# A tile's buffer is given back when its rows are weighted, with the scatter's row numbers kept in a buffer of their own

## What was changed

Row numbers of a tile are copied from `xg` to `o_dst`, a new ring of six columns, by VectorE right behind its write of `o_sb`. The scatter reads them there. The load of tile j waits for the weighting of tile j-6 (`o_ok`), which is the last reader of `xg`, in place of the landed scatter of tile j-6.

```diff
         o_sb = sb("o_sb", [P, RING, C])
+        o_dst = sb("o_dst", [P, RING], I32)
...
             def load_tile(t):
                 row = first_row(t)
                 if not (isinstance(t.j, int) and t.j < RING):
-                    sp.wait_ge(SCAT_C[t.u % 2], 16 * (t.before - RING // 2 + 1))
+                    sp.wait_ge(S["o_ok"], t.j - RING + 1)
                 sp.dma_start(xg[:, t.u, :], xrows[bass.ds(row, P), :]).then_inc(XG_IN[t.u], 16)
...
                 pool.wait_ge(S["o_ok"], t.j + 1)
                 alone()
-                g.indirect_dma_start(out, bass.IndirectOffsetOnAxis(xg[:, t.u, COL_DST:COL_DST + 1].bitcast(I32), 0),
+                g.indirect_dma_start(out, bass.IndirectOffsetOnAxis(o_dst[:, t.u:t.u + 1], 0),
                                      o_sb[:, t.u, :], None, compute_op=ALU.add).then_inc(SCAT_C[t.u % 2], 16)
...
                         dve.wait_ge(SCAT_C[pr.g], 16 * (pr.before + 1 - RING // 2))
                     v.scalar_tensor_tensor(o_sb[:, pr.u, :], B_PR[pr.g][:, 0:C], inv_pr[:, bass.ds(e_pr, 1)],
                                            bpr_s[:, bass.ds(e_pr, 1), :].rearrange("p e c -> p (e c)"), ALU.mult, ALU.add).then_inc(S["os_ok"], 1)
+                    v.tensor_copy(o_dst[:, pr.u:pr.u + 1], xg[:, pr.u, COL_DST:COL_DST + 1].bitcast(I32))
```

## What the kernel has to compute

```python
logits = x @ Wr + br
probs = jax.nn.softmax(logits, axis=-1)
topk_w, topk_i = jax.lax.top_k(probs, TOPK)
topk_w = topk_w / jnp.sum(topk_w, axis=-1, keepdims=True)
out = jnp.zeros_like(x)
for e in range(N_EXPERTS):
    w = jnp.sum(jnp.where(topk_i == e, topk_w, 0.0), axis=-1)
    he = jax.nn.gelu(x @ Wfc[e] + bfc[e], approximate=True) @ Wproj[e] + bproj[e]
    out = out + w[:, None] * he
```

## Where the time went without the edit

| | before |
|---|---|
| time, median of 3 runs (lowest to highest) | 334.01 us (330.66 to 337.69) |
| the profiled execution's own time | 331.12 us |
| its span | 329.3 us |
| TensorE matmul busy | 290.0 us (88%) |
| VectorE busy | 237.1 us (72%) |
| ScalarE busy | 215.7 us (65%) |
| GpSimd busy | 139.9 us (42%) |
| scatter onto `out` (L592), 39 of them, on GpSimd | 68.6 us, 1758 ns each |
| VectorE idle before L1176, for ScalarE's L772 | 37.3 us |
| load of a tile (L438), 39 of 97.0 KB, issue to landing | 2.0 us |
| chain that ended last: PE / DMA / DVE / issue | 38% / 18% / 17% / 10% |
| in it: scatter onto `out` / load of a tile | 11% / 3% |

### One profiled run, no edit

The page is one execution under the profiler, slowest core; times in us unless marked ns, Lnnn a source line. Parts: engine busy times, 40 slices in busy tenths (PEclk is TensorE's granted clock), DMA queues, the critical chain, the costliest instruction groups (busy, mean ns, idle before and its releaser), DMA issues.

```text
span 329.3 us, 9811 instructions
## 1 busy us (share of the span) xinstructions
PE 290.0 (88%) x2949; PEld 257.8 (78%) x2950; DVE 237.1 (72%) x754; ACT 215.7 (65%) x473; POOL 139.9 (42%) x152
## 2 busy tenths in 40 slices
PE   8988999999999999998787597997898999989930
PEld 6768787787978787886686596996897999979920
DVE  2247887878787888989789465776575887867830
ACT  2368686868769686864885264775685787768610
POOL 5000040554436271727375624325345454544451
PEclk9999999999999999999999697999999999999995
DMA  7983527164453726012313623233424334343231
GB/s 186 339 263 126 215 75 242 46 215 123 142 193 76 259 50 237 25 39 55 104 51 57 142 49 51 46 40 48 72 36 58 50 60 60 48 72 48 38 36 12
DMA packets 25131, 33.62 MB, mean 102 GB/s; under 512 B 3088, under 2 KB 22324, under 8 KB 24084
## 3 DMA queue, kind: packets, MB, share of 16 engines
q1 hardware_dynamic: 17956, 26.33, 26.6%
q0 software_dynamic: 7152, 7.02, 14.5%
HBM read 23.16 MB, written 10.17 MB: 101 GB/s over the span
## 4 chain that ended last, share of the span: by engine, by line
PE 38%; DMA 18%; DVE 17%; issue 10%; ACT 5%; SPq 4%; POOL 3%; POOLq 2%; DVEq 2%; ACTq 0%
DMA out<-o_sb,early 11%; PE ps L1438 9%; PE ps L1221 6%; PE ps L1448 6%; PE ps L1222 5%; DMA raw<-w_ffn 4%; PE ps L1376 3%; DMA early<-xrows 3%; DVE st L802 2%; POOL h_sb L560 2%; DVE raw L939 2%; ACT raw L772 1%; PE ps L1399 1%; PE ps L1400 1%; PE ps L1355 1%
## 5 line engine op out<-in xcount | busy, mean ns | idle before, releaser
L592 POOL DMA_INDIRECT out<-o_sb,early x39 | 68.6, 1758 | 77.7 <-DVE o_sb L1164 39.8
L1438 PE MATMUL ps<-xt_sb,raw 128*128 128x128 f16 x1170 | 74.5, 223 | 3.0 <-DVE raw L939 3.0
L1438 PEld LDWEIGHTS ps<-xt_sb,raw 128*128 128x128 f16 x1170 | 69.4, 100 | 3.6 <-ACT xt_sb L611 1.8
L1176 DVE SCALAR_TENSOR_TENSOR raw<-raw,g_sc 128x512 f16<-128x512 f32 x78 | 44.7, 614 | 37.3 <-ACT raw L772 37.3
L1448 PE MATMUL ps<-w_hi,raw 128*128 x468 | 63.3, 250 | 2.2 <-DVE raw L1176 2.2
L767 ACT ACTIVATE raw<-ps,inv_fc 128x512 f32<-128x512 f32 x78 | 41.2, 577 | 32.7 <-PE ps L1438 31.7
L1448 PE MATMUL ps<-w_lo,raw 128*128 x234 | 58.2, 249 | 0.0
L772 ACT ACTIVATE raw<-raw,g_sc 128x512 f16<-128x512 f32 x78 | 43.5, 610 | 0.0
L1448 PEld LDWEIGHTS ps<-w_hi,raw 128*128 128x128 f16 x468 | 39.6, 99 | 4.4 <-issue 2.5
L542 POOL DMA_INDIRECT xrows<-pay,dst x32 | 33.7, 1054 | 12.7 <-issue 12.7
L611 ACT ACTIVATE xt_sb<-ps 128x384 f16<-128x384 f16 x78 | 25.0, 373 | 15.8 <-PE ps L1307 15.8
(11 more groups left out here) (219 smaller groups left out, 560.4 us busy)
## 6 DMA issues: line engine op xcount, KB each, us to landing
raw<-w_ffn SPq DMA_DIRECT2D x8, 1344.0 KB, 7.0
early<-xrows SPq DMA_DIRECT2D x39, 97.0 KB, 2.0
raw<-w_ffn SPq DMA_DIRECT2D x8, 384.0 KB, 4.7
xcm<-x_cm SPq DMA_DIRECT2D x8, 192.0 KB, 4.4
xtm<-x_tm SPq DMA_DIRECT2D x8, 192.0 KB, 4.4
out<-t SPq DMA_DIRECT2D x8, 192.0 KB, 2.0
xrows<-padb SPq DMA_DIRECT2D x15, 97.0 KB, 3.2
bpr_s<-b_pr SPq DMA_DIRECT2D x1, 768.0 KB, 6.9
```

The source lines that it names most:

```text
L592: g.indirect_dma_start(out, bass.IndirectOffsetOnAxis(xg[:, t.u, COL_DST:COL_DST + 1].bitcast(I32), 0), o_sb[:, t.u, :], None, compute_op= ...
L1176: v.scalar_tensor_tensor(g_lo[:, fc.g, a:b, :], g_sb[:, fc.g, a:b, :], g_sc[:, bass.ds(e_fc, 1)], g_hi[:, fc.g, a:b, :], ALU.mult, ALU.sub ...
L1438: last = mm(bank(B_FC[fc.g][h], P, b - a, P)[:, f - a, :], w[:, fc.g, at + f * P:at + (f + 1) * P], xt_sb[:, fc.g, x, :], start=i == 0, st ...
```

## Measured

New time over old: 0.972, so faster.

The changed kernel took 323.14 us (median of 4 runs, 322.29 to 323.32), the kernel before 333.13 us beside it (median of 4 runs, 330.66 to 337.69). The execution of the kernel before at 337.69 us fell in a slower state and is left out of the ratio; the other three have a median of 332.25 us. The ratio is 0.972, with a 95% interval of 0.968 to 0.976: faster. The two profiled executions took 331.12 and 323.32 us, with spans of 329.3 and 321.5 us, 7.8 us apart.

The account below looks back on a forecast made before the run. The prediction took the last stage to be meant to be bound by TensorE, held up by loads waiting for landed scatters: 334.0 - 8.7 (stage) + 0.3 (copy) = 325.6 us, 8 times in 10 between 320.5 and 330.5 us.

Parts of the forecast that it names:

- TensorE's pace of 3.33 us a tile: Last stage, 39 expert tiles: the set-up is meant to be bound by TensorE at 3.33 us a tile.
- seven waits of TensorE's turning: Last stage: the turning waited 12.4 us for loads, seven times; one wait stays, the other six go.
- 8.7 us for the stage: Turnings from 215.27 to 307.26: 25 tiles in 91.99 us would take 83.3 us at 3.33 us, giving 8.7 us.
- stall of 6.20 us before tile 6: Turning's wait before 184.93: stays, as its load stands behind SyncE's padding stores and its scatter had landed long before.
- room enough: VectorE's output buffer write, two tiles after the turning: 6.7 us plus the load's 2.40 us of slack exceed any delay.
- The opposite outcome: Last stage: serialized scatters are the limit, VectorE waits, 335 us; no own chance, 0.27 for within 2%, 0.03 for slower.
- some ten microseconds earlier: A tile's load in the last stage: waits for the weighting only, some ten microseconds earlier than before the change.
- 0.3 us at the end for the copy of the row numbers: VectorE, last stage: one added 128x1 copy a tile, mostly within its waits for ScalarE, counted as 0.3 us.
- a base of 334.0 us: Whole kernel before the change: the 334.0 us from which the forecast's sum starts.

## Looking back

### Why the prediction was right

**What cost the time before.** The prediction said that the tile stage should run at TensorE's pace of 3.33 us a tile, and that it fell behind because a tile's buffer was loaded again only when a scatter had landed. That was right, and it is the main cause of the outcome. The traces show six of the seven waits of TensorE's turning (its transposing of a tile's rows, the first step of a tile) for a load gone, and 25 tiles of the stage in 84.76 us in place of 91.99 us. The runs show that it was the wait: with the load made to wait for the landed scatter again, and the row numbers still copied to their own buffer, the kernel took 331.95 us beside 331.5 us for the kernel before and 324.09 us for the changed one.

**The size of it.** The prediction took 8.7 us for the stage: 91.99 us less 25 tiles at 3.33 us. The stage gave 7.2 us, so this term was 1.5 us too large. The undisturbed pace was taken too low, as not every tile takes 3.33 us even when nothing waits. Once in six tiles, in the first step of each turn of the unrolled loop, the distance between two turnings is longer: by 0.40 us the first time (221.39 to 225.12) and 0.32 to 0.33 us the other three, and the one behind it by 0.05 us (225.12 to 228.50). The four together are the 1.5 us: 25 tiles at 3.33 us are 83.3 us, and 84.8 us were measured. The time goes between matmuls of the second matrix: one starts 0.21 us behind the one before it (224.31 to 224.52) where 0.08 us is usual. What makes this was not tried; in that step TensorE passes from one turn of the loop to the next and also reads which experts the next tiles have. It could have been read in the trace of the kernel before, where a tile within an undisturbed stretch took 3.64 us (268.40 to 272.04).

**The stall that stays.** The prediction did not count the stall of 6.20 us before tile 6 as a gain, as the load of that tile stands in SyncE's order behind the padding stores. It stayed, at 6.39 us.

**Where the scatter's wait went.** The prediction said that the wait for a landed scatter moves to VectorE's write of the output buffer, which comes two tiles or 6.7 us after the turning, and that this is room enough. It was room enough, but the distance was mis-sized to the low side: tile 13 was turned at 214.74 and its output written at 226.18, three tiles and 11.4 us later. With VectorE's write made to wait for the scatter of four tiles before in place of six, the 25 tiles took 84.77 us, as in the changed kernel (84.76 us). The opposite outcome, in which the scatters are themselves the limit and the time ends at 335 us, did not come: GpSimd's waits for its own scatters grew from 32.8 to 38.1 us and none reached TensorE.

**How much earlier the load starts.** The prediction said that a load which waits for the weighting starts some ten microseconds earlier than one which waits for the landed scatter. It is less. In the kernel before, tile 17 stalled; the weighting of tile 11, six before it, ended at 221.45 us and its scatter, started at 226.67 us, landed 3.53 us later, 8.8 us after the weighting. For tile 16 the same gap is 7.6 us. Where no scatter waits for another, the start follows the weighting by 0.8 us and the gap is some 4.4 us. Nothing hung on the ten: the six waits were 0.3 to 1.6 us each. With the load waiting for the landed scatter of seven tiles before, beside the weighting of six before, one stall of 1.43 us was left and the 25 tiles took 86.60 us; one tile of slack had given most of the gain already.

**The copy.** The prediction counted 0.3 us at the end for the copy of the row numbers. It takes 0.14 us a tile, moves what follows on VectorE by 0.06 us, and hides where VectorE waits for ScalarE (0.57 us in one step). By itself, with the load's old wait put back, it left the time at a ratio of 1.002 (0.997 to 1.006), so the 0.3 us can be neither shown nor ruled out.

**The sum.** 325.6 us were predicted, a gain of 8.4 us from a base of 334.0 us, and 323.14 us were measured. The gain was taken 1.2 us above what the stage gave and the base about 2 us too high; these two errors pull opposite ways, so part of the closeness is luck. The base was the median of three executions, one of them at 337.69 us; without that one the kernel before has 332.25 us in the first comparison, and 331.5 us in the second. The gain is 9.1 us by the first (332.25 to 323.14 us), 7.4 us by the second (331.5 to 324.09 us) and 7.8 us between the two profiled executions. Of the 7.8 us, 7.2 us are the stage and 0.5 us lie ahead of tile 13, where the traces show no effect of the change. What is over the 7.2 us is not shown to come from the change: two traces of the same changed kernel differ by 1.2 us ahead of tile 13, because TensorE's granted clock fell behind a wait of 1.3 us in one and stayed at 1.00 in the other.

### What to carry to other kernels

A buffer should be given back by its last real reader. Here one column, 4 bytes of each row, was read by the scatter and kept 97 KB of the ring in use until a DMA had landed; a copy of 0.14 us moved that column out and freed the rest 4 to 9 us sooner. Before such a change look for the next wait on the same event, and measure how long after the bottleneck engine's step it comes: here VectorE's wait for the same scatter stands 11.4 us behind the turning, and cost nothing. And take the pace of an undisturbed stage over a full turn of its loop, not from one step: here 20.34 us for six tiles (225.12 to 245.46 us), not six times 3.33 us.

### What the runs showed of the hardware

The adding scatter of 128 rows shows 1.56 to 2.4 us on GpSimd, but what waits for its landing is released 3.4 to 4.1 us after its start, and scatters that wait for one another start 4.4 to 5.0 us apart. The page "Perfetto Trace Analysis" of the Trainium skill (DMA Instruction — SWDGE (GPSIMD)) states that the profile's interval of such an instruction ends when its descriptors are written and not when the data has moved; the traces agree, by these numbers. The plain load of a tile, 97 KB, landed in 2.0 us in the median, before and after the change.

A stall can cost more than its length. In the trace with the old wait put back, TensorE idled 1.98 us, its granted clock then fell to 0.75 and 0.52 over the next 4.7 us, and the tile behind the stall took 1.7 us more. The length of the stall alone does not decide it: in two executions of the same changed kernel TensorE waited 1.3 us near 199 us, and 30 matmuls behind the wait took 2.96 us at a fallen clock in one and 1.83 us at 1.00 in the other. The kernel before shows the same fall there (3.15 us behind a wait of 1.61 us), and none behind its stalls of 1.0 to 1.6 us after 215 us. Around the stall of over 6 us before tile 6 the granted clock was 0.50 from 184 to 190 us, in the kernel before as in the changed one. What decides about the short stalls was not tried.
